# Shared expert's down projection and the first weighted row summed on TensorE in the last stage, x added there by GpSimd, plain stores

## The chip, the cores and the metric

The kernel runs on one core of a Trainium2 chip. The metric is the device time in microseconds; the kernel before took 392.28 us, the median of three runs (390.86 to 392.78).

## The reference

x has 4 sequences of 1024 tokens with 256 channels. xn is its layer norm.

```
s    = xn + Wo(R * (S * exp(first) + K) * V)       # layer norm again, token mix with the token before, then
                                                   # K, V, R = sigmoid(.) by 256x256 products;
                                                   # S_t = S_(t-1) * sigmoid(decay) + K_t, over the tokens of a sequence
comb = weights of the 2 best of 8 experts          # sigmoid(xn @ router), grouped top-k, normalised
routed = sum over those 2 of comb_e * (silu(xn @ gate_e) * (xn @ up_e)) @ down_e
shared = (silu(xn @ sw_gate) * (xn @ sw_up)) @ sw_down
out  = x + s * silu(routed + shared)
```

## The kernel before

The 4096 tokens are 32 tiles of 128, or 8 groups of 512. All instructions are placed by hand, in one program per engine, with semaphores between them; each engine works through its own in order, and so does each DMA queue. There are four stages.

1. Shared stage, for each group: `transposes` on TensorE, their split into a high and a low half (`t_hi` on ScalarE, `t_lo` on VectorE), `gate_up`, SiLU (`set_silu`) and product (`set_h`), the split of that h (`h_hi`, `h_lo`), `logits`, and `down` for the group before, whose result ScalarE copies to `shared_out` (`shared_store`). Products in two halves are three matmuls each (`product`, L1044). Between them ScalarE splits the expert weights (`expert_hi`) and normalises a later group (`set_xn`). The logits of a group are kept by ScalarE (`keep_logits`), turned by TensorE and read by VectorE.
2. Routing on VectorE (`route`), from the sigmoid of all logits (L501). It waits for TensorE's `count_chosen`, two small matmuls. From its places GpSimd scatters the rows of xn, sorted by expert, to DRAM.
3. Time mix, for each group: `mix_group` on TensorE, f32 products; GpSimd adds its output to `rows` (`add_y`, L357).
4. Routed experts: 72 tiles of sorted rows, three steps deep (`run_steps`). SP loads the rows into the ring `xring`, GpSimd scatters each result row to `expert_rows`, where the two rows of a token lie side by side.

In the last stage SP loads `expert_rows` group by group (`load_y`) into six slots in the place of the expert weights. ScalarE multiplies the first row by its weight (`gate_part`, L647), VectorE adds the second (`gate_sum`, L1014) and the shared output (`gate_add_shared`, L1022), ScalarE takes the SiLU (L632), VectorE multiplies by s (`gate_product`, L1029), and GpSimd issues a store that adds to `out` (L395). SP has copied x into `out` early on (L281), so that this addition gives the last term.

## Time and profile before

| | |
|---|---|
| median of three runs | 392.28 us |
| the profiled execution, its span | 393.19 us, 391.5 us |
| busy: TensorE, VectorE, ScalarE, GpSimd | 289.0, 285.3, 228.7, 181.8 us |
| granted TensorE clock, mean | 0.894 |
| DMA, mean | 158 GB/s, 61.86 MB |

The span runs from the first to the last instruction. Busy times overlap: what the time hangs on is read from the chain of waits and from the stretch between two of them. The granted clock is a share of 2.4 GHz; it has two levels, 1.00 and 0.50. A matmul's duration in a timeline contains its way through the array, so matmuls are measured by the distance of their starts, or in the chain, which has it. An f32 matmul of two f32 operands leaves two records.

### The profile page before, as it was taken

The page shows a single profiled execution, that of the slowest core. Times are in us where ns is not written, and L with a number is a line of the kernel's source. Part 1 is how long each engine was busy: PE and PEld are TensorE (multiplying, and loading weights), DVE is VectorE, ACT ScalarE, POOL GpSimd, SP SyncE. Part 2 cuts the span into 40 slices and gives each one's busy share as a digit, 9 for nine tenths or more (in the row PEclk, how much of TensorE's full clock was granted, in tenths as well). Part 3 has the DMA queues.
Part 4 walks back from the last instruction along what each step waited for, and adds up shares of the span by engine and source line. Part 5 has one row for each costly group of instructions (what it writes and reads, how often), then busy time and mean ns, then how long its engine had stood idle before and what let it go on. Part 6 is the DMA issues. An engine that isn't in the chain of part 4 may idle for free.

```text
span 391.5 us, 6325 instructions
## 1 busy us (share of the span) xinstructions
PE 289.0 (74%) x1635; PEld 219.1 (56%) x1635; DVE 285.3 (73%) x712; ACT 228.7 (58%) x530; POOL 181.8 (46%) x182
## 2 busy tenths in 40 slices
PE   0459889939557999999999799999999999200000
PEld 0448678723233565665565489999999999100000
DVE  4746776667499698889888457877877888159970
ACT  3757888890516496587563266666666666148630
POOL 3111304000067677777777336667666666402340
PEclk9998999997958899999999899999999999855555
DMA  7979999200012122121122406656565554299996
GB/s 252 387 318 300 315 254 383 94 1 2 0 68 95 54 95 70 68 96 68 68 83 81 135 20 185 174 175 175 162 183 170 181 167 126 70 344 366 254 184 99
DMA packets 40065, 61.86 MB, mean 158 GB/s; under 512 B 4509, under 2 KB 31136, under 8 KB 39712
## 3 DMA queue, kind: packets, MB, share of 16 engines
q1 hardware_dynamic: 28848, 40.39, 34.2%
q0 software_dynamic: 10752, 21.05, 18.7%
q8 instruction: 16, 0.26, 0.3%
q14 instruction: 17, 0.14, 0.1%
q10 hardware_dynamic: 432, 0.02, 0.1%
HBM read 30.90 MB, written 35.79 MB: 170 GB/s over the span
## 4 chain that ended last, share of the span: by engine, by line
PE 60%; DVE 18%; ACT 8%; DMA 4%; issue 4%; POOL 2%; SPq 1%; POOLq 0%; DVEq 0%; ACTq 0%
PE bank L1154 21%; PE bank L1046 10%; PE bank L1048 10%; PE bank L1047 10%; PE bank L1256 5%; DVE scratch L1014 3%; DVE scratch L1022 2%; PE bank L1275 2%; DVE rows L1029 2%; DMA wx_lo<-expert_rows 2%; ACT rows L413 2%; PE bank L1055 2%; DVE stats L771 2%; DMA rows<-x 1%; PE bank L1117 1%
## 5 line engine op out<-in xcount | busy, mean ns | idle before, releaser
L370 POOL DMA_INDIRECT sorted_rows<-rows,place x64 | 67.4, 1053 | 64.5 <-DVE rows L730 46.2
L382 POOL DMA_INDIRECT expert_rows<-scratch,dest x72 | 70.9, 985 | 38.2 <-issue 22.7
L1154 PE MATMUL bank<-scratch,wa 128*128 128x512 f32 x96 | 50.9, 680 | 10.4 <-DVE scratch L903 8.2
L1046 PE MATMUL bank<-wx_hi,in_hi 128*128 x144 | 47.0, 326 | 0.3 <-DVE in_lo L980 0.3
L1048 PE MATMUL bank<-wx_hi,in_lo 128*128 x144 | 40.7, 282 | 0.0
L980 DVE TENSOR_TENSOR in_lo<-bank,in_hi 128x256 fp32r<-128x256 f32 x72 | 30.4, 422 | 13.9 <-ACT in_hi L607 12.9
L1047 PE MATMUL bank<-wx_lo,in_hi 128*128 x144 | 40.5, 281 | 0.0
L1154 PEld LDWEIGHTS bank<-scratch,wa 128*128 128x128 f32 x96 | 20.0, 219 | 32.9 <-issue 29.3
L1046 PE MATMUL bank<-wx_hi,mid_hi 128*128 (+1 forms) x104 | 35.6, 342 | 1.9 <-ACT shared_out L488 1.8
L344 POOL TENSOR_TENSOR rstd<-tmp_a,rstd 128x8 f32<-128x8 f32 (+2 forms) x6 | 13.4, 2234 | 46.8 <-DVE tmp_a L794 37.9
L607 ACT CAST in_hi<-bank 128x256 fp32r<-128x256 f32 x72 | 27.0, 375 | 12.5 <-PE bank L1256 12.5
L612 ACT ACTIVATE scratch<-bank 128x128 f32<-128x128 f32 x72 | 20.0, 278 | 23.9 <-PE bank L1048 23.9
L537 ACT CAST mid_hi<-scratch 128x512 fp32r<-128x512 f32 x16 | 9.9, 618 | 36.5 <-DVE scratch L934 36.5
L986 DVE TENSOR_TENSOR scratch<-bank,scratch 128x128 f32<-128x128 f32 x72 | 21.0, 292 | 13.7 <-ACT scratch L612 6.9
L1154 PE MATMUL bank<-xring,wa 128*128 128x512 f32 x64 | 29.3, 594 | 0.8 <-ACT scratch L541 0.8
L1047 PE MATMUL bank<-wx_lo,mid_hi 128*128 (+1 forms) x104 | 29.4, 283 | 0.0
L1256 PE MATMUL bank<-ident,xring 128*128 128x128 f32 x144 | 28.0, 276 | 1.9 <-DMA xring<-sorted_rows 1.1
L1048 PE MATMUL bank<-wx_hi,mid_lo 128*128 (+1 forms) x104 | 29.4, 282 | 0.0
L1046 PEld LDWEIGHTS bank<-wx_hi,in_hi 128*128 128x128 f32 x144 | 27.2, 189 | 1.8 <-issue 0.7
L1047 PEld LDWEIGHTS bank<-wx_lo,in_hi 128*128 128x128 f32 x144 | 27.4, 190 | 0.0
L1048 PEld LDWEIGHTS bank<-wx_hi,in_lo 128*128 128x128 f32 x144 | 27.1, 189 | 0.0
L1046 PE MATMUL bank<-wo_hi,mid_hi 128*128 128x256 f32 x64 | 24.4, 381 | 2.1 <-DVE mid_lo L938 2.1
(173 smaller groups left out, 817.5 us busy)
## 6 DMA issues: line engine op xcount, KB each, us to landing
sorted_rows<-pad_row SPq DMA_DIRECT2D x1, 9288.0 KB, 37.4
xring<-sorted_rows SPq DMA_DIRECT2D x72, 129.0 KB, 2.4
wx_lo<-expert_rows SPq DMA_DIRECT2D x4, 1024.0 KB, 14.0
out<-rows POOLq DMA_DIRECT2D x8, 512.0 KB, 9.4
rows<-x SPq DMA_DIRECT2D x3, 1024.0 KB, 10.9
scratch<-expert_w SPq DMA_DIRECT2D x2, 1536.0 KB, 11.9
wx_hi<-expert_rows SPq DMA_DIRECT2D x3, 1024.0 KB, 14.3
expert_rows<-scratch,dest POOLq DMA_INDIRECT x72, 2.7
```

Of the source, the lines that this page charges most:

```text
L344: nc.gpsimd.tensor_tensor(to[:, tiles], of[:, tiles], to[:, tiles], ALU.pow).then_inc(root_set, 1)
L370: nc.gpsimd.indirect_dma_start(sorted_rows, bass.IndirectOffsetOnAxis(ap=place[:, t:t + 1], axis=0), rows[:, t, :], None).then_inc(scatter ...
L382: nc.gpsimd.indirect_dma_start(expert_rows, bass.IndirectOffsetOnAxis(ap=dest[:, r:r + 1], axis=0), yring[:, r % YRING, :], None, bounds_c ...
L607: nc.scalar.copy(in_hi[:, u % 2, 0:C], bank[:, u % 2, 0:C]).then_inc(e_hi_set, 1)
L612: nc.scalar.activation(silu_t[:, (u - 1) % 2, :], bank[:, 2 + (u - 1) % 2, 0:INNER], ACT.Silu).then_inc(e_silu_set, 1)
L980: nc.vector.tensor_tensor(in_lo[:, u % 2, 0:C], bank[:, u % 2, 0:C], f32(in_hi[:, u % 2, 0:C]), ALU.subtract).then_inc(e_lo_set, 1)
L986: nc.vector.tensor_tensor(h_t[:, (u - 1) % 2, :], bank[:, 2 + (u - 1) % 2, INNER:2 * INNER], silu_t[:, (u - 1) % 2, :], ALU.mult).then_inc ...
L1046: nc.tensor.matmul(out_ap, hi_l, hi_r, start=first_, stop=False)
L1047: nc.tensor.matmul(out_ap, hi_l, lo_r, start=False, stop=False)
L1048: return nc.tensor.matmul(out_ap, lo_l, hi_r, start=False, stop=last_)
L1154: mm = nc.tensor.matmul(bank[:, bank_no, :], wa[:, w, k, d * P:(d + 1) * P], mixed[:, k * GROUP:(k + 1) * GROUP], start=k == 0, stop=k == ...
L1256: mm = nc.tensor.transpose(bank[:, u % 2, k * P:(k + 1) * P], xring[:, slot, k * P:(k + 1) * P], ident[:])
```

## The change

`set_h` writes the shared expert's h of all tokens to `h_all`, and `h_hi`, `h_lo`, `down` and `shared_store` are gone. ScalarE builds for each tile a diagonal matrix of the first weights (`diagonals`), one every second step of the expert loop. In the last stage TensorE makes for each tile, in PSUM, the sum of two f32 matmuls (`sums`): h times the shared down weights, and the diagonal times the first y row. VectorE adds the second row there, ScalarE takes the SiLU there, VectorE multiplies by s. x is loaded a second time, during the expert loop; GpSimd adds it for groups 0 to 6 and VectorE for group 7, and SP stores the result plainly. The early copy of x to `out` is gone. `decay`'s sigmoid and `set_xt(0, 0)` move to the two sides of the scores' sigmoid, `count_chosen` to before the V projection of group 0, and `z_transposes(0)` to behind the last logits.

ScalarE from the logits of group 6 to the first parts of the time mix, before:

```order
L433 COPY odd_mix_v<-bank 16x512
L452 ACTIVATE scratch<-bank,vec 128x512 x2
L437 CAST mid_hi<-scratch 128x512
L488 COPY shared_out<-bank 128x1024
L501 ACT_TABLE_LOAD
L501 ACTIVATE scratch<-scratch 128x256
L513 ACTIVATE scratch<-scratch,vec 128x512 x2
L513 ACTIVATE xring<-scratch,vec 128x512 x4
```

and now:

```order
L431 ACTIVATE scratch<-bank 128x512
L442 COPY odd_mix_v<-bank 16x512
L495 ACT_TABLE_LOAD
L495 ACTIVATE decay<-vec 128x2
L497 ACTIVATE scratch<-scratch 128x256
L457 ACTIVATE scratch<-bank,vec 128x512 x2
L510 ACTIVATE scratch<-scratch,vec 128x512 x2
L510 ACTIVATE xring<-scratch,vec 128x512 x4
```

`odd_mix_v<-bank 16x512` are the logits kept, `scratch<-bank,vec` is `set_xt`, `scratch<-scratch 128x256` the scores' sigmoid. The copies to `mid_hi` and `shared_out` are gone, the table load and decay stand ahead of the scores, `set_xt` behind them.

TensorE in group 0 of the time mix (`xring,wa` are the R and V projections, `before` and `ones` the counting matmuls, `ident,scratch` transposes), before:

```order
L1154 MATMUL bank<-scratch,wa 128x512 x4
L1154 MATMUL bank<-xring,wa 128x512 x8
L1117 MATMUL bank<-ident,scratch 128x128 x8
L1148 MATMUL bank<-odd_mix_v,before 128x256
L1149 MATMUL bank<-odd_mix_v,ones 128x256
L1203 MATMUL bank<-ident,scratch 1x128
```

and now:

```order
L1116 MATMUL bank<-scratch,wa 128x512 x4
L1116 MATMUL bank<-xring,wa 128x512 x4
L1110 MATMUL bank<-odd_mix_v,before 128x256
L1111 MATMUL bank<-odd_mix_v,ones 128x256
L1116 MATMUL bank<-xring,wa 128x512 x4
L1083 MATMUL bank<-ident,scratch 128x128 x8
L1166 MATMUL bank<-ident,scratch 1x128
```

The counting matmuls now stand between the R and the V projection.

VectorE in the last stage, the first groups, before:

```order
L1014 SCALAR_TENSOR_TENSOR scratch<-wx_hi,weight,scratch 128x256 x4
L1022 TENSOR_TENSOR scratch<-scratch,shared_out 128x1024
L1014 SCALAR_TENSOR_TENSOR scratch<-wx_lo,weight,scratch 128x256 x4
L1022 TENSOR_TENSOR scratch<-scratch,shared_out 128x1024
L1029 TENSOR_TENSOR rows<-scratch,rows 128x4x256
L1014 SCALAR_TENSOR_TENSOR scratch<-wx_hi,weight,scratch 128x256 x4
L1022 TENSOR_TENSOR scratch<-scratch,shared_out 128x1024
```

and now:

```order
L991 SCALAR_TENSOR_TENSOR bank<-wx_hi,weight,bank 128x256 x4
L991 SCALAR_TENSOR_TENSOR bank<-wx_lo,weight,bank 128x256 x4
L1001 TENSOR_TENSOR rows<-bank,rows 128x4x256
L991 SCALAR_TENSOR_TENSOR bank<-wx_hi,weight,bank 128x256 x4
L1001 TENSOR_TENSOR rows<-bank,rows 128x4x256
```

The addition of `shared_out` has gone, and the adds and products read PSUM (`bank`).

The diff, without most declarations and the lines that only lose an argument or a wait:

```diff
+X_LINEAR = 5
...
         rows = sb("rows", [P, TILES, ROW])
-        shared_out = sb("shared_out", [P, TILES * C])
+        h_all = sb("h_all", [P, TOKENS])
+        diagonals = sb("diagonals", [P, TILES, P])
+        shared_down = sb("shared_down", [P, C])
         wx_hi = sb("wx_hi", [P, EXPERTS + 1, EW], F32R)
...
         scratch = sb("scratch", [P, 8196])
-        shared_end = TILES * C
-        wo_stage = shared_out[:, shared_end - KC * C:shared_end].rearrange("p (k c) -> p k c", k=KC)
+        wo_stage = h_all[:, TOKENS - KC * C:TOKENS].rearrange("p (k c) -> p k c", k=KC)
         stage = scratch[:, 0:9 * EW].rearrange("p (e w) -> p e w", e=9)
         silu_g = scratch[:, 9 * EW:9 * EW + GROUP]
-        h_shared = scratch[:, 9 * EW + GROUP:9 * EW + 2 * GROUP]
...
-        ACC = 4
-        acc = [scratch[:, YRING * C + n * GK:YRING * C + (n + 1) * GK].rearrange(
-            "p (t c) -> p t c", t=GT) for n in range(ACC)]
+        x_again = scratch[:, YRING * C:YRING * C + X_LINEAR * GK].rearrange("p (g t c) -> p g t c", g=X_LINEAR, t=GT)
+        x_of = [x_again[:, g] for g in range(X_LINEAR)] + [
+            a.rearrange("p (t c) -> p t c", t=GT) for a in
+            (odd_mix_v[:], wa[:, 0:2].rearrange("p w k c -> p (w k c)"), tables[:].rearrange("p a n -> p (a n)"))]
         y_slots = [w[:].rearrange("p e w -> p (e w)").bitcast(F32)[:, 0:Y_SLOTS * GK].rearrange(
...
                 if c == 0:
-                    sp.dma_start(stage[:, SHARED], expert_w[:, SHARED]).then_inc(shared_in, 16)
+                    sp.dma_start(stage[:, SHARED, 0:EW - C], expert_w[:, SHARED, 0:EW - C]).then_inc(shared_in, 16)
             sp.dma_start(wo_stage, wo).then_inc(attn_in, 16)
+            sp.dma_start(shared_down[:], expert_w[:, SHARED, EW - C:EW]).then_inc(shared_down_in, 16)
             for e in range(0, EXPERTS, 4):
...
-            sp.dma_start(out_rows, x_rows).then_inc(x_copied, 16)
...
                     load_sorted(k * XRING + XRING + r, r, True)
+                if k == 0:
+                    sp.wait_ge(s_set, GROUPS)
+                sp.dma_start(x_of[k], x_tiles[:, k * GT:(k + 1) * GT, :]).then_inc(x_again_in, 16)
...
                 if g >= Y_SLOTS:
-                    sp.wait_ge(routed_set, GT * (g - Y_SLOTS + 1))
+                    sp.wait_ge(first_done, g - Y_SLOTS + 1)
+                    sp.wait_ge(sum_set, g - Y_SLOTS + 1)
                 load_y(g, 0, GT, y_in[g % Y_SLOTS])
+            for g in range(GROUPS):
+                if g < GROUPS - 1:
+                    sp.wait_ge(out_set, g + 1)
+                else:
+                    sp.wait_ge(last_out_set, 1)
+                sp.dma_start(out_tiles[:, g * GT:(g + 1) * GT, :], x_of[g]).then_inc(out_out, 16)
             sp.wait_ge(out_out, 16 * GROUPS)
...
-            pool.wait_ge(x_copied, 16)
-            for g in range(GROUPS):
+            pool.wait_ge(x_again_in, 16 * GROUPS)
+            for g in range(GROUPS - 1):
                 pool.wait_ge(gated_set, g + 1)
-                pool.dma_start(out_tiles[:, g * GT:(g + 1) * GT, :], rows[:, g * GT:(g + 1) * GT, 0:C],
-                               accum_op=ALU.add).then_inc(out_out, 16)
+                nc.gpsimd.tensor_tensor(x_of[g], x_of[g], rows[:, g * GT:(g + 1) * GT, 0:C],
+                                        ALU.add).then_inc(out_set, 1)
...
             act.dma_start(router_f[:], router).then_inc(router_in, 16)
-            act.sem_inc(down_free, 1)
             act.wait_ge(vec_in, 16)
-            nc.scalar.activation(decay[:], vec[:, v_decay, :], ACT.Sigmoid).then_inc(params_set, 1)
             nc.scalar.activation(first[:], vec[:, v_first, :], ACT.Exp).then_inc(params_set, 1)
             def set_xn(g):
...
-            def h_hi(g, b):
-                act.wait_ge(h_set, g + 1)
-                nc.scalar.copy(mid_hi[:, b, :], h_shared).then_inc(hhi_set, 1)
             def set_z(g):
...
                 keep_logits(g)
-                if g == GROUPS - 1:
-                    set_xt(0, 0)
-                h_hi(g, b)
                 if g == 0:
...
                     nc.scalar.copy(wo_hi[:], wo_stage).then_inc(attn_hi_set, 1)
-                else:
-                    shared_store(g - 1)
                 if g == GROUPS - 2:
...
-            def shared_store(g):
-                act.wait_ge(down_done, g + 1)
-                act.wait_ge(attn_lo_set, 1)
-                nc.scalar.copy(shared_out[:, g * GT * C:(g + 1) * GT * C], bank[:, 5:7, :]).then_inc(down_free, 1)
...
             act.wait_ge(shared_in, 16)
-            nc.scalar.copy(wx_hi[:, SHARED], stage[:, SHARED]).then_inc(shared_hi_set, 1)
+            nc.scalar.copy(wx_hi[:, SHARED, 0:EW - C], stage[:, SHARED, 0:EW - C]).then_inc(shared_hi_set, 1)
             t_hi(0, 0)
...
+            act.wait_ge(vec_in, 16)
+            nc.scalar.activation(decay[:], vec[:, v_decay, :], ACT.Sigmoid).then_inc(params_set, 1)
             act.wait_ge(logit_read, GROUPS)
-            act.wait_ge(h_set, GROUPS)
             nc.scalar.activation(scores, logit, ACT.Sigmoid).then_inc(score_set, 1)
+            set_xt(0, 0)
             def set_edge(g):
...
                         copy_y(GROUPS - 1, pair, False)
+                    act.wait_ge(weights_set, 2)
+                elif s % 2 == 0 and s // 2 <= TILES:
+                    t = s // 2 - 1
+                    nc.scalar.mul(diagonals[:, t, :], ident[:], weight1[:, t:t + 1]).then_inc(diagonal_set, 1)
             def step(s):
...
             def gate_silu(g):
                 act.wait_ge(sum_set, g + 1)
-                nc.scalar.activation(acc[g % ACC], acc[g % ACC], ACT.Silu).then_inc(silu_y_set, 1)
-            def y_landed(g, t):
-                if g == 0:
-                    act.wait_ge(y_first[t], 16)
-                elif t == 0:
-                    act.wait_ge(y_in[g % Y_SLOTS], 16 if g % Y_SLOTS == 0 else 16 * (g // Y_SLOTS + 1))
-            def gate_part(g):
-                if g >= ACC:
-                    act.wait_ge(gated_set, g - ACC + 1)
-                for t in range(GT):
-                    y_landed(g, t)
-                    nc.scalar.mul(acc[g % ACC][:, t, :], y_slots[g % 2][:, g // 2 % (Y_SLOTS // 2), t, 0:C],
-                                  weight1[:, g * GT + t:g * GT + t + 1]).then_inc(part_set, 1)
-            act.wait_ge(weights_set, 2)
-            gate_part(0)
-            for g in range(1, GROUPS):
-                gate_part(g)
-                gate_silu(g - 1)
-            gate_silu(GROUPS - 1)
+                at_ = 2 * (g % 4)
+                nc.scalar.activation(bank[:, at_:at_ + 2, :], bank[:, at_:at_ + 2, :],
+                                     ACT.Silu).then_inc(silu_y_set, 1)
+            for g in range(GROUPS):
+                gate_silu(g)
         def route(dve, link, meanwhile):
...
-            def set_h(g, first_=False):
+            def set_h(g):
                 dve.wait_ge(silu_set, g + 1)
                 dve.wait_ge(up_done, g + 1)
-                if not first_:
-                    dve.wait_ge(hlo_set, g)
-                nc.vector.tensor_tensor(h_shared, bank[:, 3, :], silu_g, ALU.mult).then_inc(h_set, 1)
-            def h_lo(g, b, first_=False):
-                dve.wait_ge(hhi_set, g + 1)
-                if not first_:
-                    dve.wait_ge(down_done, g)
-                nc.vector.tensor_tensor(mid_lo[:, b, :], h_shared, f32(mid_hi[:, b, :]),
-                                        ALU.subtract).then_inc(hlo_set, 1)
+                nc.vector.tensor_tensor(h_all[:, g * GROUP:(g + 1) * GROUP], bank[:, 3, :], silu_g,
+                                        ALU.mult).then_inc(h_set, 1)
             def read_logits(g):
...
+            def group_banks(g):
+                return bank[:, 2 * (g % 4):2 * (g % 4) + 2, :].rearrange("p b (t c) -> p (b t) c", c=C)
             def gate_sum(g, b, n):
+                dve.wait_ge(first_done, g + 1)
                 for t in range(GT):
-                    dve.wait_ge(part_set, g * GT + t + 1)
-                    nc.vector.scalar_tensor_tensor(acc[g % ACC][:, t, :], y_slots[b][:, n, t, C:2 * C],
-                                                   weight2[:, g * GT + t:g * GT + t + 1], acc[g % ACC][:, t, :],
-                                                   ALU.mult, ALU.add).then_inc(routed_set, 1)
-            def gate_add_shared(g):
-                dve.wait_ge(routed_set, g * GT + GT)
-                flat = acc[g % ACC].rearrange("p t c -> p (t c)")
-                nc.vector.tensor_tensor(flat, flat, shared_out[:, g * GT * C:(g + 1) * GT * C],
-                                        ALU.add).then_inc(sum_set, 1)
+                    there = group_banks(g)[:, t]
+                    ins = nc.vector.scalar_tensor_tensor(there, y_slots[b][:, n, t, C:2 * C],
+                                                         weight2[:, g * GT + t:g * GT + t + 1], there,
+                                                         ALU.mult, ALU.add)
+                ins.then_inc(sum_set, 1)
             def gate_product(g):
...
                 row = rows[:, g * GT:(g + 1) * GT, 0:C]
-                nc.vector.tensor_tensor(row, acc[g % ACC], row, ALU.mult).then_inc(gated_set, 1)
+                to = row if g < GROUPS - 1 else group_banks(g)
+                nc.vector.tensor_tensor(to, group_banks(g), row, ALU.mult).then_inc(gated_set, 1)
...
                 gate_sum(g, g % 2, g // 2 % (Y_SLOTS // 2))
-                gate_add_shared(g)
                 if g >= 1:
...
+            dve.wait_ge(gated_set, GROUPS)
+            dve.wait_ge(x_again_in, 16 * GROUPS)
+            to = x_of[GROUPS - 1]
+            nc.vector.tensor_tensor(to, group_banks(GROUPS - 1), to, ALU.add).then_inc(last_out_set, 1)
...
-            def down(g, b):
-                pe.wait_ge(hhi_set, g + 1)
-                pe.wait_ge(hlo_set, g + 1)
-                pe.wait_ge(down_free, g + 1)
-                for t in range(GT):
-                    tok = slice(t * P, (t + 1) * P)
-                    mm = product(bank[:, 5 + t // 2, (t % 2) * C:(t % 2 + 1) * C],
-                                 mid_hi[:, b, tok], mid_lo[:, b, tok],
-                                 wx_hi[:, SHARED, EW - C:EW], wx_lo[:, SHARED, EW - C:EW], True, True)
-                mm.then_inc(down_done, 1)
             def logits(g, b, first_=False):
...
                 logits(g, b, g == 0)
-                if g == GROUPS - 1:
-                    pe.wait_ge(tlo_set, GROUPS)
-                    z_transposes(0)
-                if g >= 1:
-                    down(g - 1, 1 - b)
                 turn_logits(g, g == 0)
...
                 shared_group(g)
-            down(GROUPS - 1, 1)
+            pe.wait_ge(tlo_set, GROUPS)
+            z_transposes(0)
...
                         y_out(g - 1, d)
+                if not before_:
+                    count_chosen()
                 pe.wait_ge(mix_v_set, 2 * g + 2)
...
                     z_transposes(1)
-                    count_chosen()
                     pe.wait_ge(column_set, 1)
...
+            def y_landed(g, t):
+                if g == 0:
+                    pe.wait_ge(y_first[t], 16)
+                elif t == 0:
+                    pe.wait_ge(y_in[g % Y_SLOTS], 16 if g % Y_SLOTS == 0 else 16 * (g // Y_SLOTS + 1))
+            def sums(g):
+                if g >= 4:
+                    pe.wait_ge(gated_set, g - 3)
+                for t in range(GT):
+                    tile = g * GT + t
+                    to = bank[:, 2 * (g % 4) + t // 2, t % 2 * C:(t % 2 + 1) * C]
+                    nc.tensor.matmul(to, h_all[:, tile * P:(tile + 1) * P], shared_down[:], start=True, stop=False)
+                    y_landed(g, t)
+                    mm = nc.tensor.matmul(to, diagonals[:, tile, :], y_slots[g % 2][:, g // 2 % (Y_SLOTS // 2), t, 0:C],
+                                          start=False, stop=True)
+                mm.then_inc(first_done, 1)
+            pe.wait_ge(shared_down_in, 16)
+            pe.wait_ge(diagonal_set, TILES)
+            pe.wait_ge(e_lo_set, SORTED_TILES)
+            pe.wait_ge(e_h_set, SORTED_TILES)
+            pe.wait_ge(e_hlo_set, SORTED_TILES)
+            for b in range(2):
+                pe.wait_ge(e_y_set[b], (SORTED_TILES + 1 - b) // 2)
+            for g in range(GROUPS):
+                sums(g)
 def kernel(**inputs):
```

## Rows read from the trace of the kernel before

**Rows 1.** Busy time by stage: stretch, length, engines, clock, DMA share, GB/s.

```profile
222.00:335.50 113.50, 111.37 (x886) 106.18 (x886) 85.12 (x323) 70.09 (x254) 70.40 (x71) 0.98 0.52 154
335.50:342.90 7.40, 0.03 (x1) 0.00 (x0) 0.42 (x1) 0.00 (x0) 2.69 (x3) 0.73 0.24 71
345.00:355.00 10.00, 0.00 (x0) 0.00 (x0) 6.92 (x11) 6.14 (x12) 0.00 (x0) 0.50 1.03 375
349.70:378.50 28.80, 0.00 (x0) 0.00 (x0) 28.02 (x43) 19.84 (x36) 7.72 (x7) 0.50 1.14 291
```

**Rows 2.** The chain of waits, last stage: start us, us, what.

```profile
341.89 7.79 DMA wx_lo<-expert_rows
...
354.32 1.59 DVE scratch L1014 x4
...
355.94 1.22 DVE scratch L1022
357.16 1.14 DVE rows L1029
...
378.50 1.27 POOL out L395
```

**Rows 3.** Timeline of ScalarE, end of shared stage: start us, us, instruction [idle before].

```profile
66.72 1.01 ACT L418 CAST in_hi<-bank 128x1024 fp32r<-128x1024 f32 x1 [0.17 <-PE bank L1055]
68.17 0.60 ACT L422 ACTIVATE scratch<-bank 128x512 f32<-128x512 f32 x1 [0.44 <-PE bank L1048]
...
70.45 0.57 ACT L433 COPY odd_mix_v<-bank 16x512 f32<-16x512 f32 x1 [0.95 <-PE bank L1089]
70.93 0.61 ACT L437 CAST mid_hi<-scratch 128x512 fp32r<-128x512 f32 x1
71.89 1.02 ACT L488 COPY shared_out<-bank 128x1024 f32<-128x1024 f32 x1 [0.34 <-PE bank L1048]
...
75.14 1.55 ACT L427 CAST wx_hi<-scratch 128x768 fp32r<-128x768 f32 x2
...
77.08 0.56 ACT L433 COPY odd_mix_v<-bank 16x512 f32<-16x512 f32 x1
...
80.41 1.28 ACT L501 ACT_TABLE_LOAD   x1
81.70 0.42 ACT L501 ACTIVATE scratch<-scratch 128x256 f32<-128x256 f32 x1
```

**Rows 4.** Timeline of TensorE and VectorE, routing.

```profile
95.34 0.42 DVE L704 TENSOR_TENSOR odd_mix_v<-scratch 128x256 bf16<-128x256 f32 x1
...
96.31 5.39 PE L1154 MATMUL bank<-xring,wa 128*128 128x512 f32 x12 [0.78 <-ACT scratch L541]
...
102.82 0.69 DVE L708 TENSOR_TENSOR_SCAN odd_mix_v<-tables,bank 128x256 f32<-128x256 f32 x1 [7.06 <-PE bank L1149]
```

**Rows 5.** Busy time in short stretches of the K projection, same columns.

```profile
88.00:90.00 2.00, 2.00 (x4) 0.77 (x3) 2.00 (x4) 0.30 (x1) 0.00 (x0) 0.50 0.00 0
93.00:94.00 1.00, 1.00 (x3) 0.38 (x2) 0.93 (x3) 0.00 (x0) 0.00 (x0) 0.94 0.00 0
```

**Rows 6.** The page's groups by line: ScalarE's copies in the expert loop.

```profile
L607 ACT CAST in_hi<-bank 128x256 fp32r<-128x256 f32 x72 | 27.0, 375 | 12.5 <-PE bank L1256 12.5
```

**Rows 7.** The chain of waits, time-mix stage: f32 products of 512 columns.

```profile
132.37 3.43 PE bank L1154 x8
```

**Rows 8.** DMA issues by line: count, KB each, us from issue to landing.

```profile
xring<-sorted_rows SPq DMA_DIRECT2D x72, 129.0 KB, 2.4
...
rows<-x SPq DMA_DIRECT2D x2, 512.0 KB, 5.0
```

**Rows 9.** Timeline of GpSimd and VectorE side by side, time-mix stage.

```profile
147.45 2.17 POOL L357 TENSOR_TENSOR rows<-scratch,rows 128x1024 f32<-128x1024 f32 x1 [1.09 <-ACT scratch L548]
...
148.22 0.69 DVE L930 TENSOR_TENSOR scratch<-scratch,bank 128x512 f32<-128x512 f32 x1 [1.36 <-PE bank L1154]
...
148.94 1.23 DVE L934 TENSOR_TENSOR scratch<-scratch 128x512 f32<-128x512 f32 x1
```

21 lines of the change are left out of this document (8 added, 13 removed).

## The prediction

> **What bounds the kernel now.** I read four views in this order. First the table of busy time by stage [rows 1]: it shows a routed-expert loop (222.0 to 335.5 us) in which TensorE is busy for 111.4 of 113.5 us, and after it a last stage of 56 us in which TensorE does nothing, VectorE is busy for 28.0 of 28.8 us (349.7 to 378.5) and the clock granted to TensorE is 0.50. Then the chain of waits [rows 2]: after the last expert tile it is a transfer of y rows (7.79 us), then seven rounds on VectorE alone: four scaled adds 1.59, the addition of the shared output 1.22, the product 1.14, so 3.95 to 3.98 us a round, with ScalarE beside it. It ends with GpSimd's last issues of accumulating stores, from 378.50 on, and then some 10 us in which only their data move, to 391.5. Third the timelines of ScalarE at the end of the shared stage [rows 3] and of TensorE and VectorE in the routing [rows 4], since the edit also touches these. Last the granted clock in short stretches [rows 5].
>
> **Part 1, the shared stage (to about 82 us).** Per group of 512 tokens ScalarE loses the two copies for the down projection (L437 0.61 us, L488 1.02 us), VectorE the low half, TensorE twelve matmuls. In the groups that carry the steady period of 6.8 us I book nothing for it: after the copy L488 ScalarE still waits 0.17 us for transposes, and then 0.44 us for the gate matmuls before the SiLU [rows 3]. The removed work lies in the shadow of that wait, and the loop from transposes to gate to SiLU to weight copy to normalisation to logits does not hold it. In one earlier group, near 52 us, L488 does delay the SiLU, by about 0.3 us (a small term without a row of its own). It is otherwise in the last two groups. ScalarE keeps the logits of group 6 at 70.45 (0.3 earlier now), then L437 and L488 no longer stand ahead of the weight copies and set_z. These ran from the end of L488 (72.8) to 76.6, 3.8 us; from 70.7 on they end at 74.5. The SiLU of group 7 starts there, and the last logits are kept at about 75.1, where TensorE's own work on that group ends by my estimate, against 77.08 [rows 3]: 2.0 us. Behind that, before has the z transforms, L437, L488 and a table load (1.28 us) up to the scores at 81.70 [rows 3]. Now there are only the 0.56 us copy, the table load, which no longer waits for the logits to come back because decay's sigmoid stands ahead of it, and decay's 0.2 us: scores at 77.1. Together 4.6 us. What is late next: set_xt and part_k(0) come after the scores and end at about 80.2; the first mixture on VectorE stands 4.0 us behind the scores, at 81.0, so it is covered by 0.8 us.
>
> **Part 2, the counting matmuls.** VectorE writes the chosen experts at 95.34 and then waits 7.06 us, to 102.82, for two small matmuls [rows 4]. They stand behind the V projection and eight transposes. The R projection's second half is four of the twelve records of 5.39 us that begin at 96.31 [rows 4], so it ends at 98.0; the counting matmuls now come there and VectorE's scan can start at 98.5. That is 4.3 us, on the path: positions, the scan of the recurrence and the next mixtures all follow on VectorE. The delayed V projection is needed only in finish_rwkv, some 10 us later; its delay of 0.25 us is hidden. ScalarE's parts for group 1 are ready ahead of VectorE, by an estimated 1.7 us. Sum of parts 1 and 2: 8.9 us, carried unchanged through the time-mix stage, where TensorE paces it.
>
> **Part 3, the expert loop.** ScalarE gets 32 multiplications of 128x128, one every two steps. It idles 12.5 us before 72 copies of 128x256 that take 375 ns each [rows 6], and the new operation is half as wide and stands in the steps that lack the y copy. Cost 0 to 1 us, I take 0. SP gets eight loads of 512 KB of x among the xring loads; the copy of x into the output goes from the start. Such a load landed in 5.0 us beside others, an xring load in 2.4 [rows 8]; the ring has eight slots, so a load is issued some five steps of 1.5 us (113.5 us for 75 steps, [rows 1]) before its rows are needed. Cost 0 to 8 us (a stall of 1 us at each), I take 0.
>
> **Part 4, the last stage.** Added: per group, eight f32 matmuls of 256 columns. The trace has none. It has f32 products of 512 columns, each as two records, 3.43 us for eight records at the full clock, 0.43 each [rows 7]; half the columns give 0.215 a record, 0.43 a matmul, 3.44 us a group. At a granted 0.50 the same work takes twice that, 6.9 us. These are the ends; I take the full clock once TensorE has run, for this reason: it falls in the gap after the experts (a mean of 0.73 from 335.5 to 342.9, then 0.50 [rows 1]), so it is low when y arrives; in the K projection, started at half clock at 87.2, it was back at 93.1 under back-to-back f32 matmuls [rows 5], 5.9 us later. Here TensorE restarts at 342.9, the end of that gap, and has cold work without a gap to about 349.0 (seven matmuls of 0.86), so group 0 is finished at 349.0. Group 1's rows land at 349.7 [rows 2]; with the clock back, seven matmuls more give 352.7. Then six groups at 3.44: 373.3.
>
> The Trainium skill ("TensorE: Matmul & The Clock Gate", section "HAM oscillation — how this bites in real kernels") speaks against the change: matmul bursts that wait for DMA in between start at half clock every time. By that rule the stage would take 6.9 us a group. The trace agrees for the first gap (0.73, then 0.50); whether the later ones are long enough is the first rival below.
>
> VectorE has per group four adds (1.59) and the product (1.14), 2.7 us, less than 3.44; GpSimd's addition of x is 2.17 us [rows 9]. Where GpSimd's addition ran, a product of two SBUF operands took 1.23 us instead of 0.69, while one with a PSUM operand kept its 0.69 [rows 9]; here every VectorE operation has a PSUM operand, so I book nothing. A PSUM destination has no row; the ends are 0 and about 0.1 us per operation, I take 0, since VectorE has 0.7 us to spare.
>
> [...]
>
> The y rows are 8.4 MB; at 375 GB/s [rows 1] they are in by about 365, ahead of group 7's turn at 369.9. The plain stores go behind them on the same queue, 4.2 MB more, 11 us, about 376 in all if nothing waits: no bound.
>
> End: 373.3 + sum 1.6 + SiLU 1.05 + product 1.2 + addition of x 1.2 = 378.4; GpSimd's last addition ends there too (product of group 6 at 376.1, + 2.2). Two stores of 512 KB then, between 2.4 and 5.0 us for issue and landing plus 0.4 [rows 8]; I take 4.4: 382.8. Against 391.5: 8.7 us.
>
> **Sum.** 8.9 + 8.7 = 17.6 us. The profiled execution took 393.2 (span 391.5), so 375.6; it stands 0.9 above the median of 392.28. I forecast 375.0 for the median.
>
> **Rivals.**
> (a) The clock stays at one half in the last stage. For: the rule above, and it does fall in the gap. Against: from 349.7 TensorE has 3.4 us of work per round with gaps under 1 us. Price: group 1 ends at 355.8, six groups at 6.9 give 397.0, the tail behind it 9.5: 406.5 less 8.9, a span of 397.6 and a time of 398. It turns the result into a loss from 3.44 + 17.6/7 = 5.9 us a group, 0.74 us a matmul. This is the one slower case.
> (b) Half of the early gain does not arrive: another engine is late where I took the 4.6 or 4.3 us, for instance the first mixture waiting for ScalarE, or the counting matmuls for the sigmoid copy. 375.0 + 4.5 = 379.5.
> (c) The x loads delay the xring loads, or the last stage runs at the pace of DMA (1.5 MB a round at 375 GB/s are 4.0 us instead of 3.44, 3.4 us over six rounds). 378 to 383.
> (d) The clock is back some 2 us sooner in the K projections and in the last stage, and the stores land in 2.4 us [rows 8]: 1 + 0.5 + 2 us less, 371.5.
>
> **Chances.** Forecast 0.62, (a) 0.07, (b) 0.12, (c) 0.14, (d) 0.05. The forecast's own range is 372.5 to 378; for 8 in 10 it reaches to (b) and most of (c) above and (d) below: 371.5 to 381.5. A difference under 0.5% (2 us) could not be told from none. Faster by more than that is (a) left out, 0.92 with 0.01 for what lies between the cases; within it 0.01; slower 0.07.
>
> **What would show it.** Right: the scores' sigmoid near 77, VectorE's scan of counts near 94 (98.5 less 4.6), an expert loop of the same 113.5 us shifted by about 9, f32 records of about 0.215 us at a granted 1.00 from the second group of the last stage on, VectorE waiting for TensorE between groups, and an end about 9.5 us after the last matmul. Wrong: PEclk 0.50 up to the end, TensorE in the expert loop waiting for xring, TensorE in the last stage waiting for y rows beyond group 1, or a VectorE without idle time there.

## The result and the profile after

The changed kernel took 379.93 us, the median of four runs (377.09 to 381.75), against 391.57 for the kernel before on the same chip (390.38 to 392.78). The ratio is 0.9691, with a 95% interval of 0.9654 to 0.9728: a gain of 12.1 us, between 10.6 and 13.5. Forecast were 375.0, in a range of 371.5 to 381.5. The time lies in the range, which reached up to the rivals, and 4.9 us above the forecast; the forecast's own range, 372.5 to 378, it missed.

The profiled execution of the changed kernel took 378.6 us, its span is 376.8. Its page, with the busy time of the engines and the shares of the chain that ended last:

```profile
PE 306.3 (81%) x1667; PEld 231.1 (61%) x1667; DVE 271.1 (72%) x697; ACT 210.7 (56%) x513; POOL 186.6 (50%) x181
...
PE 73%; DVE 9%; ACT 9%; issue 3%; DMA 2%; POOL 1%; DVEq 0%; SPq 0%; ACTq 0%; POOLq 0%
```

The stretches of after that answer to [rows 1], and those of the last stage (stretch, length, PE, PEld, DVE, ACT, POOL busy, granted clock, DMA share, GB/s):

```profile
212.00:324.60 112.60, 109.85 (x886) 104.69 (x886) 85.54 (x324) 79.16 (x287) 70.40 (x71) 1.00 0.64 193
324.60:331.90 7.30, 0.69 (x3) 0.30 (x2) 0.42 (x1) 0.00 (x0) 2.69 (x3) 0.68 0.25 68
331.90:337.70 5.80, 5.78 (x14) 4.62 (x15) 0.00 (x0) 0.00 (x0) 0.00 (x0) 0.52 0.93 315
337.70:362.30 24.60, 24.60 (x114) 21.07 (x112) 18.40 (x34) 7.06 (x7) 11.41 (x6) 1.00 0.95 345
362.30:376.80 14.50, 0.00 (x1) 0.00 (x0) 5.20 (x7) 1.01 (x1) 3.79 (x2) 0.59 0.37 124
```

The fourth line is the new last stage: TensorE is busy without a gap at the full clock, VectorE for three quarters of it. The chain of waits has TensorE there in place of the rounds of VectorE in [rows 2]; its end reads (start, us, what):

```profile
361.87 0.45 PE bank L1270 x2
...
362.34 1.67 DVE bank L991 x4
364.01 1.13 DVE rows L1001
365.13 1.20 DVE bank L1001
...
366.35 1.22 DVE tables L1014
```

I cut both profiled executions at the same instructions. "Forecast" is the prediction's own sum, moved to the same cuts.

| stretch | before | forecast | after |
|---|---|---|---|
| start to the scores' sigmoid | 81.70 | 77.1 | 76.77 |
| to VectorE's scan of counts | 21.12 | 16.8 | 16.89 |
| to the first transposes of the expert loop | 117.32 | 117.3 | 117.18 |
| to the last expert matmul | 115.38 | 115.4 | 113.78 |
| to the last matmul of the sums | none | 37.8 | 37.68 |
| to VectorE's last operation | 43.89 (from the experts) | 5.1 | 5.27 |
| to the end of the span | 12.09 | 4.4 | 9.23 |
| sum | 391.5 | 373.9 | 376.8 |

Two rows miss by more than half a microsecond: the end, by 4.8 us upwards, and the expert loop, by 1.6 us downwards. What follows the last addition in after, and after the last GpSimd issue in before (its data flow until 387.2):

```profile
370.00:372.00 2.00, 0.00 (x0) 0.00 (x0) 0.00 (x0) 0.00 (x0) 0.00 (x0) 0.50 0.70 242
372.00:374.00 2.00, 0.00 (x0) 0.00 (x0) 0.00 (x0) 0.00 (x0) 0.00 (x0) 0.50 0.00 0
374.00:376.80 2.80, 0.00 (x0) 0.00 (x0) 0.00 (x0) 0.00 (x0) 0.00 (x0) 0.50 0.00 0
```

```profile
386.00:388.00 2.00, 0.00 (x0) 0.00 (x0) 0.00 (x0) 0.00 (x0) 0.00 (x0) 0.50 0.53 83
388.00:390.00 2.00, 0.00 (x0) 0.00 (x0) 0.00 (x0) 0.00 (x0) 0.00 (x0) 0.50 0.00 0
390.00:391.50 1.50, 0.00 (x0) 0.00 (x0) 0.00 (x0) 0.00 (x0) 0.00 (x0) 0.50 0.00 0
```

In both no data move in the last 4 to 5 us, and no engine is busy. The prediction read before's last 10 us as data in flight.

### The profile page after: what moved, and what is told of

The parts are those of the page before. It is cut to its first block, busy times and chain, and to the rows that moved or that the text cites. A ratio compares the mean times of both kernels' runs of the same rounds, so it can differ in the third digit from the quotient of the medians.

```text
span 376.8 us, 6349 instructions
## 1 busy us (share of the span) xinstructions
PE 306.3 (81%) x1667; PEld 231.1 (61%) x1667; DVE 271.1 (72%) x697; ACT 210.7 (56%) x513; POOL 186.6 (50%) x181
## 3 DMA queue, kind: packets, MB, share of 16 engines
q0 software_dynamic: 6528, 16.86, 12.1%
## 4 chain that ended last, share of the span: by engine, by line
PE 73%; DVE 9%; ACT 9%; issue 3%; DMA 2%; POOL 1%; DVEq 0%; SPq 0%; ACTq 0%; POOLq 0%
PE bank L1116 21%; PE bank L1023 11%; PE bank L1025 10%; PE bank L1024 10%; PE bank L1218 5%; PE bank L1270 4%; PE bank L1268 4%; ACT rows L422 3%; PE bank L1032 2%; PE bank L1237 2%; DVE stats L753 1%; PE bank L1083 1%; DMA rows<-x 1%; DVE scratch L876 1%; ACT scratch L510 1%
## 5 line engine op out<-in xcount | busy, mean ns | idle before, releaser
L1116 PE MATMUL bank<-scratch,wa 128*128 128x512 f32 x96 | 49.0, 658 | 10.5 <-DVE scratch L876 8.2
L1116 PEld LDWEIGHTS bank<-scratch,wa 128*128 128x128 f32 x96 | 19.2, 210 | 31.7 <-issue 28.4
L1023 PE MATMUL bank<-wx_hi,mid_hi 128*128 x72 | 26.3, 366 | 0.2 <-DVE mid_lo L963 0.2
L633 ACT ACTIVATE bank<-bank 128x1024 f32<-128x1024 f32 x8 | 8.1, 1008 | 32.8 <-DVE bank L991 32.8
L368 POOL TENSOR_TENSOR rows<-scratch,rows 128x1024 f32<-128x1024 f32 x8 | 17.4, 2173 | 15.1 <-ACT scratch L545 15.1
```

The lines of the kernel that those rows point to most:

```text
L368: nc.gpsimd.tensor_tensor(row, y_new.rearrange("p (t c) -> p t c", t=GT), row, ALU.add).then_inc(s_set, 1)
L1023: nc.tensor.matmul(out_ap, hi_l, hi_r, start=first_, stop=False)
L1116: mm = nc.tensor.matmul(bank[:, bank_no, :], wa[:, w, k, d * P:(d + 1) * P], mixed[:, k * GROUP:(k + 1) * GROUP], start=k == 0, stop=k == ...
```

## The experiments

Twelve kernels ran, in three groups of four, each group on one chip beside the kernel before, whose medians there were 392.17, 392.42 and 391.89. Ratios are to these. One kernel's times spread by 4 to 9 us, so where a stage is in question its length in the profiled execution decides, cut as in the table above.

### The counting matmuls alone, both ways

```diff
 # e1_count_late: the changed kernel
-                if not before_:
-                    count_chosen()
                 pe.wait_ge(mix_v_set, 2 * g + 2)
...
                     z_transposes(1)
+                    count_chosen()
```

> The changed kernel with one edit taken back: the two counting matmuls stand behind the V projection and the eight transposes again. The changed kernel has a median of 379.93. Theory: the early gain is the sum of two parts, and this one is worth 4.3 us on the path (V projection 3.44 at full clock and eight transposes stand ahead of the scan of counts again), so 384.2. Rival: ScalarE (set_xt, set_z, part) has become the late one beside the routing, since its part for group 1 ends at 102.94 and VectorE takes it up at 103.25; then part of the edit's worth was already lost and putting it back costs only 1 to 3 us: 381 to 383.

`e2_before_count_early` makes the opposite edit, in the kernel before.

> The kernel before with one edit only: the two counting matmuls ahead of the V projection. Theory: 4.3 us of the 7.06 us wait goes, the other parts being untouched: 391.57 - 4.3 = 387.3. Rival: in the kernel before, something else stands beside that wait (ScalarE's set_xt and parts for group 1), so that only 1 to 3 us arrive: 388.5 to 390.5.

Measured: 384.76 us (ratio 0.9816, 0.9776 to 0.9857) and 388.59 us (0.9897, 0.9853 to 0.9940). From scores to scan the changed kernel has 16.89 us and this one 21.25; the kernel before has 21.12 and with the edit 16.76. So 4.4 us each way, with the edit alone and as the last of several: the theory holds. The whole times differ by 4.8 and 3.6 us between medians; the second, 388.59, lies in the rival's range, but they spread too widely to decide. In each pair the time at half clock in this stretch is the same, 10.2 us and 6.8 us, so the clock is not the difference. VectorE's scan in the changed kernel, with its wait in brackets, 2.85 us where [rows 4] have 7.06:

```profile
93.66 0.69 DVE L690 TENSOR_TENSOR_SCAN odd_mix_v<-tables,bank 128x256 f32<-128x256 f32 x1 [2.85 <-PE bank L1111]
```

### ScalarE's order at the scores

```diff
 # e3_scores_behind: the changed kernel
-            nc.scalar.activation(decay[:], vec[:, v_decay, :], ACT.Sigmoid).then_inc(params_set, 1)
+            set_xt(0, 0)
             act.wait_ge(logit_read, GROUPS)
             nc.scalar.activation(scores, logit, ACT.Sigmoid).then_inc(score_set, 1)
-            set_xt(0, 0)
 # decay's sigmoid goes back to the start
```

> The changed kernel with ScalarE's order at the end of the shared stage taken back: decay's sigmoid at the start of the program, set_xt(0) ahead of the scores' sigmoid. Theory: the table load (1.28 us) waits for the logits again and the two set_xt operations (about 0.6 us each) stand ahead of it, the scores come 2 us later, the routing chain on VectorE starts 2 us later and the whole program ends about 2 us later: 381.9. Rival: the first mixture, which needs set_xt and part_k, was only just covered (0.8 us by the prediction), so that with set_xt earlier part of the delay is won back on the other side, below 1 us: 380.0 to 380.9.

Measured: 382.39 us (0.9724, 0.9676 to 0.9772). ScalarE in the changed kernel, from the copy of the last logits, and in this one:

```profile
74.78 0.57 ACT L442 COPY odd_mix_v<-bank 16x512 f32<-16x512 f32 x1 [0.20 <-PE bank L1055]
75.37 1.28 ACT L495 ACT_TABLE_LOAD   x1
76.66 0.20 ACT L495 ACTIVATE decay<-vec 128x2 f32<-128x2 f32 x1
76.77 0.40 ACT L497 ACTIVATE scratch<-scratch 128x256 f32<-128x256 f32 x1
```

```profile
77.23 0.57 ACT L443 COPY odd_mix_v<-bank 16x512 f32<-16x512 f32 x1 [0.20 <-PE bank L1054]
79.45 1.45 ACT L458 ACTIVATE scratch<-bank,vec 128x512 f32<-128x512 f32 x2 [1.65 <-PE bank L1082]
...
82.21 0.42 ACT L497 ACTIVATE scratch<-scratch 128x256 f32<-128x256 f32 x1
```

From the copy to the scores it is 1.99 us against 4.98, so the scores come 3.0 us later behind the same copy: the delay is larger than the 2 us of the theory. From the copy to the scan it is 18.88 against 20.50, only 1.6 later, but that is not the rival's doing. The first mixture starts 3.93 us behind the scores in the changed kernel and 3.94 here, without a wait for ScalarE in either, so nothing was won back by the earlier `set_xt`. What differs is the K projection behind it, first in the changed kernel, then here, then in a kernel that equals the changed one up to its last stage (the shared halves first, below):

```profile
82.26 6.69 PE L1116 MATMUL bank<-scratch,wa 128*128 128x512 f32 x8 [5.36 <-DVE scratch L876]
```

```profile
87.72 5.30 PE L1115 MATMUL bank<-scratch,wa 128*128 128x512 f32 x8 [8.36 <-DVE scratch L875]
```

```profile
82.47 5.07 PE L1116 MATMUL bank<-scratch,wa 128*128 128x512 f32 x8 [5.35 <-DVE scratch L876]
```

The changed kernel's profiled execution has 10.2 us at half clock between scores and scan, this one 8.8 and the third 6.8. The third needs 15.26 us from scores to scan, this one 15.51. So with the clock nearly alike the whole 3.0 us of ScalarE's order stay on the path; the 2.5 us between the medians agree with it.

### The expert loop without its additions

```diff
 # e4_loop_bare: the changed kernel
-                sp.dma_start(x_of[k], x_tiles[:, k * GT:(k + 1) * GT, :]).then_inc(x_again_in, 16)
...
-                    nc.scalar.mul(diagonals[:, t, :], ident[:], weight1[:, t:t + 1]).then_inc(diagonal_set, 1)
...
-                    mm = nc.tensor.matmul(to, diagonals[:, tile, :], y_slots[g % 2][:, g // 2 % (Y_SLOTS // 2), t, 0:C],
+                    mm = nc.tensor.matmul(to, ident[:], y_slots[g % 2][:, g // 2 % (Y_SLOTS // 2), t, 0:C],
```

> The changed kernel without the eight loads of x into the spare buffers and without the 32 multiplications that make the diagonals in the expert loop (the last stage uses the identity in their place and adds what the buffers hold, so the output is another). Theory: both lie beside other work, the expert loop keeps its 114 us and the time is that of the changed kernel, 379.9, within 1 us. Rival: the loads cost the xring loads and the scatters some time (xring landing has gone from 2.4 to 2.7 us) and the loop or the gap behind it would be 1 to 3 us shorter: 377 to 379.

Measured: 382.56 us (0.9759, 0.9718 to 0.9800). It is not faster than the changed kernel, so the rival falls; that it is 2.6 us slower lies outside the theory's 1 us too. The stretches of the loop in this kernel, and in the changed kernel's second profiled execution (below):

```profile
211.97:327.31 115.34, 111.72 (x888) 106.38 (x888) 86.80 (x326) 71.15 (x256) 70.50 (x71) 0.99 0.54 155
```

```profile
212.97:326.73 113.76, 110.34 (x888) 104.94 (x888) 86.76 (x326) 79.86 (x288) 70.39 (x71) 1.00 0.65 194
```

With the loads and the 32 multiplications (ScalarE 79.9 us busy against 71.2) the loop is not longer but 1.6 us shorter. The clock tells why: where it stayed up through the loop, the loop's length is 113.7 to 114.1 us, and where it was at half for 3.4 us near the loop's start, 114.9 to 115.5, over all profiled executions. The two of the kernels from before are of the second kind, seven of the twelve of after and its variants of the first. Within the second kind the bare loop takes 115.34 us, three with the additions 115.32 to 115.45 and a fourth 114.91. So part 3 costs nothing that shows, and the 1.6 us that the table shows for the loop are the clock, not the loads or the multiplications. Why the bare kernel is slower by the other microsecond is open.

### A clock that stays up in the last stage, and a shorter path

```diff
 # e5_warm: 15 matmuls without use ahead of the sums
+            for n in range(15):
+                nc.tensor.matmul(bank[:, 7, 0:C], h_all[:, n * P:(n + 1) * P], shared_down[:], start=True, stop=True)
             for g in range(GROUPS):
                 sums(g)
 # e6_shared_first: the shared halves of groups 0 to 3 ahead of the first wait
+            for g in range(4):
+                for t in range(GT):
+                    shared_half(g, t)
             for g in range(GROUPS):
                 sums(g)
 # e9_no_gap: e6, and the gap behind group 0 filled too
+            def fill(n):
+                for _ in range(n):
+                    nc.tensor.matmul(bank[:, 7, 0:C], h_all[:, 0:P], shared_down[:], start=True, stop=True)
+            for g in range(3):
+                for t in range(GT):
+                    shared_half(g, t)
+            fill(4)
+            sums(0)
+            fill(4)
+            for t in range(GT):
+                shared_half(3, t)
```

> The changed kernel with 15 matmuls more, whose results are overwritten, between the expert loop and the first y rows. In the changed kernel TensorE stands idle for 6.0 us there (325.9 to 331.9), restarts at a granted 0.50 and has matmuls of 0.85 us until 337.7. Theory: the idle gap is what lowers the clock; filled, the matmuls take 0.43 from the start and TensorE, which sets the pace of the stage, ends 2.9 us sooner, unless the y rows come too late for it: 377.0. Rival: the first groups wait for y rows (the rows of group 1 landed at about 338 at the latest), so the warm clock wins under 1 us: 379.0 to 379.9.

> The changed kernel with the same 64 matmuls in another order: the shared halves of groups 0 to 3, 16 matmuls, go ahead of the first wait for y rows (two tiles that share a bank form one accumulation). Theory: they fill the gap of 6.0 us, so the clock stays up, and TensorE has 48 matmuls of 0.43 left when y arrives, 20.6 us, less than VectorE's 8 rounds of 1.67 + 1.13 = 22.4; VectorE becomes the bound, its last sum ends about 331.9 + 1.7 + 22.4 - 1.1 = 354.9 in place of 364.0, and the time is 379.9 - 9 = 371. Rival: transfers of y rows (8.4 MB at the 390 GB/s that the trace shows at most, 21.5 us from 330) with the stores beside them become the bound, and 3 to 6 us are won: 374 to 377.

> As the kernel with the shared halves first, with one more gap filled: in that kernel TensorE waited 3.2 us between group 0 and group 1 for the y rows of group 1 (332.6 to 335.8), its clock fell to 0.50 and stayed there until about 341, and VectorE stood idle for 4.8 us. Here the shared half of group 3 and eight matmuls without use (four before group 0, four behind it) take the place of the idle time. Theory: the clock stays up, groups 1 to 3 are finished 2.6 us sooner, VectorE (2.88 us a group) sets the pace and its last operation comes 2.5 to 3.5 us closer to the first y matmul than with the shared halves first (34.3 us there). Rival: the rows of groups 2 and 3 land too late for it, or TensorE's 3.45 us for the groups 4 to 7 stays the bound: under 1 us, 33.3 or more.

Measured: 380.62 us (0.9691, 0.9635 to 0.9746), 380.67 us (0.9668, 0.9615 to 0.9721) and 380.28 us (0.9681, 0.9628 to 0.9733). From the first y matmul to VectorE's last operation it is 34.9, 34.3 and 34.6 us; the eight kernels with the changed kernel's stage have 35.7 to 36.7, mean 36.2. So 1.3 to 1.9 us are won, and counted from the last expert matmul 0.9 to 1.6. The theories had 2.9, 9 and, for the last, 4.4 to 5.4 (2.5 to 3.5 below 34.3); it came 0.3 us above 34.3, as its rival allowed. In all three the stage began at a granted 1.00: the theory of the clock holds, its worth does not. What TensorE waits for (engine and line, waited for, us, times, longest), with the matmuls without use:

```profile
PE bank L1270 <- DMA wx_lo<-expert_rows: 1.8, 1, 1.8
```

and with the shared halves first:

```profile
PE bank L1272 <- DMA wx_lo<-expert_rows: 2.8, 1, 2.8
PE bank L1272 <- DMA wx_hi<-expert_rows: 1.4, 2, 1.0
```

Group 1's rows are late as soon as TensorE isn't; without these edits, too, it waited 0.5 to 1.7 us for them in seven of the eight executions, all but the first. VectorE in the last kernel shows what comes then:

```profile
340.82 1.67 DVE L991 SCALAR_TENSOR_TENSOR bank<-wx_lo,weight,bank 128x256 f32<-128x256 f32 x4 [3.45 <-PE bank L1272]
...
343.53 1.66 DVE L991 SCALAR_TENSOR_TENSOR bank<-wx_hi,weight,bank 128x256 f32<-128x256 f32 x4
...
346.23 1.66 DVE L991 SCALAR_TENSOR_TENSOR bank<-wx_lo,weight,bank 128x256 f32<-128x256 f32 x4
...
350.08 1.66 DVE L991 SCALAR_TENSOR_TENSOR bank<-wx_hi,weight,bank 128x256 f32<-128x256 f32 x4 [1.07 <-PE bank L1272]
...
353.53 1.66 DVE L991 SCALAR_TENSOR_TENSOR bank<-wx_lo,weight,bank 128x256 f32<-128x256 f32 x4 [0.66 <-PE bank L1272]
```

Three bounds follow each other. Up to group 1 it is the transfer; here VectorE's 3.45 us of waiting also hold 1.2 us of the filling itself, since group 1's rows had landed at 337.7 and its matmuls began at 338.9, behind the eight without use and the shared half of group 3. For groups 2 and 3 it is VectorE (2.7 us apart, no wait), with the transfer just as fast (the groups land 2.7 us apart). From about group 4 on it is TensorE again (3.45 us apart), since PSUM's eight banks hold only four groups ahead and groups 4 to 7 still need all eight matmuls. I had taken the 16 matmuls moved ahead as if they shortened the whole stage. None of the three is shown to be faster than the changed kernel, although the two shortest times of all, 374.5 and 376.0 us, are of the one with the shared halves first: its other four lie between 380.3 and 382.4.

### The last group in halves

```diff
 # e7_first_and_halves: as e6_shared_first; SiLU, product, addition and store of group 7 by two tiles
+                nc.scalar.activation(bank[:, at_, :], bank[:, at_, :], ACT.Silu).then_inc(silu_y_set, 1)
...
+                to = x_of[last][:, 2 * h:2 * h + 2]
+                nc.vector.tensor_tensor(to, there, to, ALU.add).then_inc(last_out_set, 1)
```

> As the kernel with the shared halves first, and the last group's SiLU, product, addition of x and store in two halves. Theory: the tail behind the last scaled adds is SiLU 1.01, product 1.20, addition 1.22, then a 512 KB store; in halves the SiLU is hidden and the last store has 256 KB, 1.0 + 0.6 us less: 1.6 below the kernel with the shared halves first, about 369.5. Rival: the store's fixed cost and what follows it set the end, and the fixed parts of shorter instructions eat the rest: 0 to 0.7 us.

Measured: 379.62 us (0.9675, 0.9630 to 0.9720), and from the last matmul to VectorE's last operation 5.49 us against 5.27. The rival's side holds, nothing is won. VectorE's end:

```profile
364.44 1.22 DVE L1010 TENSOR_TENSOR rows<-bank,rows 128x1024 f32<-128x1024 f32 x1
365.57 0.69 DVE L1021 TENSOR_TENSOR bank<-bank,rows 128x512 f32<-128x512 f32 x1
```

The product of group 6 (364.44) already stood beside the SiLU of group 7, so there was no SiLU to hide, and each half costs 0.69 us where half of 1.22 is 0.61. Nor would a shorter tail on VectorE have ended this program sooner, as the next experiments show.

### What the end of the span is made of

```diff
 # e8_one_store: only group 0 is stored
+                if g == 0:
+                    sp.dma_start(out_tiles[:, g * GT:(g + 1) * GT, :], x_of[g]).then_inc(out_out, 16)
+            sp.wait_ge(out_out, 16)
 # e10_vector_last: e8, and VectorE goes on
+            for n in range(GROUPS):
+                nc.vector.tensor_tensor(rows[:, n * GT:(n + 1) * GT, 0:C], group_banks(GROUPS - 1), to, ALU.mult)
 # e11_stores_again: the changed kernel, all stores a second time behind the last wait
+            for g in range(GROUPS):
+                sp.dma_start(out_tiles[:, g * GT:(g + 1) * GT, :], x_of[g]).then_inc(out_out, 16)
+            sp.wait_ge(out_out, 16 * 2 * GROUPS)
```

> The changed kernel with the stores of groups 1 to 7 left out (seven eighths of the output are not written). In the changed kernel the last addition ends at 367.5, the last data move at 371.5, and the span ends at 376.8. Theory: the 5.3 us behind the last data are the end of the program, whatever ran last; without stores the span ends 5 us after the last addition, 367.5 + 5 = 372.5, time 374.3, less about 0.5 if the y loads run faster. Rival: they are the time that a store needs to be reported as complete; then the span ends within 1 us of the last addition, 368.5, time 370.3.

> The kernel with one store, with eight more products of 1.22 us on VectorE behind its last addition, 9.8 us, while all other engines have nothing left (it too leaves out seven eighths of the output). There the span ended 9.3 us behind the last addition, without any store. Theory: the program's end takes about 9.2 us behind the last instruction of any engine: the span is longer by 9.8 us, 386.5 or so, 9.2 behind VectorE's last product. Rival: the 9.3 us belong to another engine than VectorE (GpSimd, whose last addition ends at the same time) or to the queues, and run beside VectorE's products: the span ends 1 to 3 us behind VectorE's last product.

> The changed kernel with all eight stores of 512 KB issued a second time at the very end, 4.2 MB more. In the changed kernel the span ends 9.2 us behind the last addition and 5.25 us behind the last data. Theory: two things run side by side, 9.2 us from the last computing instruction and 5.25 us from the last data, so the span ends 5.25 us behind the last data again, about 13 us later than in the changed kernel. Rival: the end starts only when the queue's last wait is over and takes the whole 9.2 us: the span ends 9.2 us behind the last data.

Measured: 379.15 us (0.9641, 0.9585 to 0.9696), and in one execution each 383.44 and 393.05 us. All three spans end elsewhere than my theories said. The last two ran once each. The end of the kernel with one store, span 376.5:

```profile
364.84 2.17 POOL L407 TENSOR_TENSOR wa<-wa,rows 128x1024 f32<-128x1024 f32 x1 [1.28 <-DVE rows L1002]
```

Nothing is stored at that end (VectorE's last addition ends at 367.2), and still 9.3 us pass behind the last addition. That overturns both answers I had (5 us, or under 1). With VectorE going on, span 381.7:

```profile
369.90 2.17 POOL L407 TENSOR_TENSOR wa<-wa,rows 128x1024 f32<-128x1024 f32 x1 [1.28 <-DVE rows L1002]
...
372.30 9.14 DVE L1019 TENSOR_TENSOR rows<-bank,tables 128x1024 f32<-128x1024 f32 x8
```

VectorE works until 381.44, 0.26 us before the end: it needs no 9 us of its own, as the rival said (which had 1 to 3 us in place of the 0.26). And with the stores doubled, span 391.3 (the last columns are clock, DMA share and GB/s):

```profile
388.00:390.00 2.00, 0.00 (x0) 0.00 (x0) 0.00 (x0) 0.00 (x0) 0.00 (x0) 0.50 1.04 346
390.00:391.30 1.30, 0.00 (x0) 0.00 (x0) 0.00 (x0) 0.00 (x0) 0.00 (x0) 0.50 0.31 102
```

Data move until about 390.55, 0.75 us before the end; neither 5.25 nor 9.2 us follow them. So neither the data nor SP's queue is what the changed kernel's last 5 us wait for. Measured from the end of each engine's last instruction to the end of the span (spans have one decimal, so a difference of 0.05 us is none):

| kernel | ScalarE | VectorE | GpSimd | SP | data |
|---|---|---|---|---|---|
| before | 13.35 | 12.09 | 10.38 | - | 4.2 |
| changed | 11.75 | 9.23 | 9.42 | 8.47 | 5.3 |
| in halves | 12.26 | 9.09 | 9.50 | 7.51 | 5.3 |
| one store | 11.82 | 9.30 | 9.49 | - | none |
| VectorE last | 11.95 | 0.26 | 9.63 | - | none |
| stores again | 20.99 | 18.47 | 18.66 | 5.24 | 0.75 |

GpSimd has one value wherever nothing else lasts longer: 9.4 to 9.5 us in the ten executions of after and its variants other than the last two of the table, and 10.38 and 10.52 in the two of before, where its last instruction issues a store. The traces also show what it is.
```profile
L95 POOLq DRAIN  x1: 11443/11443/11443, 365.2 to 365.2; - x1
L95 DVEq DRAIN  x1: 1261/1261/1261, 366.4 to 366.4; - x1
L95 SPq DRAIN  x1: 7/7/7, 372.0 to 372.0; - x1
L95 POOLq EVENT_SEMAPHORE  x2: 17/17/17, 376.7 to 376.7; - x2
```

GpSimd's starts beside its last addition and ends at 376.6, 9.2 us behind that addition, 4.6 us behind SP's and 0.2 us before the end of the span. With VectorE last:

```profile
L95 POOLq DRAIN  x1: 11443/11443/11443, 369.9 to 369.9; - x1
L95 DVEq DRAIN  x1: 9024/9024/9024, 372.5 to 372.5; - x1
```

and with the stores again:

```profile
L95 POOLq DRAIN  x1: 11448/11448/11448, 370.4 to 370.4; - x1
L95 SPq DRAIN  x1: 7/7/7, 391.1 to 391.1; - x1
```

In all fourteen profiled executions the span ends 0.2 us behind the last of the five DRAINs. That is VectorE's with VectorE last (381.5 of 381.7), SP's with the stores again (391.1 of 391.3), and GpSimd's in the other twelve. GpSimd's ends 9.2 us behind its last addition in all twelve kernels of after's kind, also where the span goes on, and 10.1 and 10.3 us behind its last store issue in the two of before's kind. So the end waits for GpSimd's closing, and the stores run beside it. In the changed kernel the next to end is SP's at 372.0; by my estimate from these ends a GpSimd that stopped earlier could bring up to 4.6 us. No kernel tried that, and what GpSimd's DRAIN does in its 11.4 us is open.

### The changed kernel once more

> The changed kernel once more. The experiments spread more than the first four times of it (377.1 to 381.8): 379.8 to 384.3 for the one without loads in the loop, which should equal it. Theory: the changed kernel spreads as much, over stretches at half clock whose place in the run varies, and its median over six more runs lies between 379.5 and 382, so the gain is 10 to 12 us rather than 12.1 exactly. Rival: the first four runs stand for it, 379.9 within 0.5.

Measured: 379.93 us (376.76 to 381.84), ratio 0.9686 (0.9643 to 0.9729): the same as in the first four, to the hundredth. The median suits the rival, and the theory's 379.5 to 382 too; the spread is the theory's. In the profiled executions the start up to the scores is 76.77 us in one and 78.88 in the other; over the eleven executions that have this start it is 76.8 to 80.2, mean 78.4, against 81.7 and 81.8 in the two that have the old one. In it 6.8 us or more pass at half clock in all eleven, and 3.4 in the two. The stretch where the difference arises, before and after:

```profile
32.00:44.00 12.00, 10.66 (x66) 8.38 (x65) 8.78 (x29) 9.73 (x17) 2.01 (x1) 1.00 1.10 288
44.00:56.00 12.00, 11.12 (x67) 8.80 (x67) 10.02 (x29) 9.67 (x16) 2.27 (x1) 1.00 1.10 293
```

```profile
32.00:44.00 12.00, 7.81 (x47) 5.40 (x46) 8.85 (x30) 7.18 (x13) 1.64 (x1) 1.00 1.09 294
44.00:56.00 12.00, 10.57 (x47) 7.45 (x45) 8.48 (x25) 7.92 (x13) 2.28 (x1) 0.86 1.10 290
```

Without the down products TensorE is busy for 7.8 of 12 us instead of 10.7, and its clock then falls; 47 matmuls take 10.57 us where 67 took 11.12. ScalarE's SiLU shows what this costs, in the group in which the clock was at half and in the next:

```profile
47.05 0.60 ACT L431 ACTIVATE scratch<-bank 128x512 f32<-128x512 f32 x1 [1.60 <-PE bank L1025]
...
53.87 0.60 ACT L431 ACTIVATE scratch<-bank 128x512 f32<-128x512 f32 x1 [0.45 <-PE bank L1025]
```

From one copy of the logits to the next a steady group takes 6.8 us in both kernels; with one of these added stretches in it, it takes 7.7 to 9.0. That the stretches at half clock cost the time is so shown within each run. That the removed matmuls are the cause of them is read from the two groups of kernels; no run put work back to keep the clock up there.

## Why the prediction was right, and where not

- **Part 1, the scores at 77.1, gain 4.6.** In the first profiled execution 76.77, gain 4.9. That was a lucky one: the mean over eleven is 78.4, gain 3.4. Of the two terms ScalarE's order arrived: from the copy of the last logits to the scores 1.99 us in place of 4.62 (2.6 forecast). The other, the last logits 2.0 us earlier, came to 0.7 in the mean (76.4 in place of 77.08). The last group did become shorter, 5.07 us in place of 6.64, and the one near 52 us gave 1.0 (7.80 to 6.81) where 0.3 was named and none booked. The step "I book nothing" for the steady groups missed what went the other way: TensorE loses work too, and the runs show 3.4 us or more at half clock added, which took back about 2 us. That the one causes the other is not shown, as said above.
- **Part 2, the counting matmuls, 4.3.** Measured 4.4, alone and in place. The scan came at 93.66, forecast "near 94". Scores to scan 16.89 against 16.8.
- **Part 3, the expert loop at no cost.** Right: the bare loop was not shorter. That it was 1.6 us shorter in the profiled execution is from the clock.
- **Part 4, the sums.** The first y matmul came 7.3 us behind the experts (7.4 forecast), matmuls took 0.85 and then 0.43 us, the clock was back 5.6 us after the restart (5.9 from the K projection), a group took 3.45 (3.44), and the last matmul came 37.7 us behind the experts (37.8). VectorE waited 0.66 us a group, and its product kept its 1.22 us beside GpSimd's addition of 2.17: no contention. From the first y matmul to VectorE's last operation the seven other executions with this stage took 0.4 to 1.0 us more, with a wait for group 1's rows. The tail up to the last addition was 5.27 for 5.1 us. The shape was slightly wrong: behind the last sum stands the product of group 6, not a SiLU, of about the same length.
- **The end, "I take 4.4".** This is the step that failed: 9.2 us. It priced the issue and landing of the last stores by [rows 8] and let the span end there. The stores did take about that (last data 4.0 us behind the addition, SP's DRAIN 4.5), but beside them GpSimd's DRAIN runs 9.2 us behind its last addition, and the span ends 0.2 us behind it, whether or not anything is stored. Before has 10.4 us at that place, and the prediction read them as "only their data move", though its trace has no data in the last 4.2. With 9.2 in place of 4.4 the forecast would have been 379.8. That this is so near to 379.93 is in part luck: a start 1.3 us longer in the mean and other stages up to 1 us shorter cancel.
- **The rivals.** (a) fell: the full clock returned and stayed. The Trainium skill's "HAM oscillation — how this bites in real kernels" ("TensorE: Matmul & The Clock Gate") describes a kernel in which the clock falls in each of its waits for DMA. The trace agrees for the wait of 6.0 us behind the experts, and so does the kernel with the shared halves first, whose clock fell once more when TensorE waited 2.8 us for group 1. It did not fall again in the seven executions that waited 0.5 to 1.7 us there, nor in the one that waited 1.8. (b), half of the early gain missing, happens to give 379.5, but it is not what happened: 3.4 and 4.4 of the 4.6 and 4.3 us arrived in the mean. (c) fell: no wait for x rows, and none for y rows beyond group 1. (d) fell as a sum: in some executions the clock was back sooner (the K projection took 5.07 us in place of 6.69), but the end was longer, not shorter.

## What to carry to other kernels

Look at the end of the profile before for the closing instructions of each engine (here the DRAINs on the line of the kernel's head) and at which of them ends last; carry its distance from that engine's last work into the sum beside the path of the last stores, and take the longer. When work is removed from TensorE in a stage that other engines pace, leave room for more time at half clock there, which here took back part of the gain. Compare two executions of a stage only where their time at half clock is alike. When one stage has three candidates for its pace (transfer, VectorE, TensorE), a piece moved ahead shortens only the part in which its engine is the bound.

## What was unexpected in the hardware

- The end of the span: 0.2 us behind the last of the engines' DRAINs in all fourteen executions. GpSimd's ends 9.2 us behind its last addition, or 10.1 to 10.3 behind its last store issue; the others follow their last work by 0.1 us at most, and SP's stands 0.5 us behind the last data.
- The spread: the stages of one program come in different lengths, 15.3 to 16.9 us from scores to scan and 113.7 to 115.5 in the expert loop. The shorter ones are those in which less of the stage's matmuls ran at half clock (the K projection took 5.07 us in the shortest and 6.7 in the longest). Where in the program such a stretch falls differs between executions of the same kernel.
